# GpSimd splits the row maxima, and the sign moves into the key stack's constant rows

## The chip, the cores and the metric

The kernel runs on one core of a Trainium2 chip. Its time is the device time of one execution in microseconds; the profile is one execution taken by the hardware profiler. The engines go by these names: PE is TensorE (PEld its weight loads), DVE is VectorE, ACT is ScalarE, POOL is GpSimd, SP is SyncE.

## The reference

The input is 16 sequences of 256 tokens with 128 channels, all float32. After a layer normalization each sequence goes through two transformer layers, then through a normalization and an addition to the input; all 4096 tokens then go through a router to 32 experts with a capacity of 160 tokens, and are normalized and added again. The part that matters here is the attention of each layer (16 heads of 8 channels):

```python
att = jnp.einsum('bhqd,bhkd->bhqk', q, k) * scale
att = jnp.where(allowed[None, None], att, neg_inf)
att = jax.nn.softmax(att, axis=-1)
y = jnp.einsum('bhqk,bhkd->bhqd', att, v)
```

The softmax subtracts each query row's largest score before the exponential.

## The kernel before, in words

An **item** is one sequence in one layer; there are 32. Items are pipelined: in one step (`step(w)`, present on each engine) seven items stand at different stages. `next` has its row maxima made, `cur` its transposed scores, exponentials and weighting, `post` its attention output, `last` its feed-forward part, `final` the last normalization of a sequence, `router` the input of the router, `pre`, `raw` and `proj` the input normalizations and the projection. From the ninth item on, a step with a final item takes turns with a step that has a router and a raw item.

Scores are products of bfloat16 stacks: the rows of the query stack `q_stack` and the key stack `k_stack` hold three-way split parts of q and k, mask rows, and three rows from ROW_MAX on. On the query side these three rows hold the split row maxima, on the key side a constant.

For head j of 16, TensorE makes the row scores of `next` (`row_blocks`, L962, into `sm_ps`, two slots), of which VectorE takes the maxima (L779, `maxes`); and the transposed scores of `cur` (`column_blocks`, L970 to L972, into `st_ps`, two slots), which ScalarE exponentiates (L872). The heads are handled in two halves of eight, g = 0 and g = 1.

The path of the maxima of one half: VectorE splits the 128x16 float32 maxima, negated, into three bfloat16 parts (`minus_max`, L748, L750, L753, L755, each waiting for the one before); TensorE transposes them (`turn_maxima`, L996); VectorE copies the result to `nm_rows` (`minus_max_rows`, L762); SyncE writes them into the query stack (`max_rows`, L573); and TensorE's transposed scores of that half wait for them (at j = 0 or j = 8). The half g = 0 of `next` is split by VectorE after its maximum of head 8, transposed by TensorE at j = 9, copied at j = 10. The half g = 1 of `cur` is split after the next step's first maximum, transposed at j = 2, copied at j = 3.

Each engine works through its instructions in the order written; semaphores tie the engines. TensorE's order within a step is written out by hand: after the transposition at j = 2 come the q and k projection (L1057), at j = 3 the transposition of the raw attention output (L1070), at j = 5, 9 and 13 the weighting with v (L984), at j = 8 the first feed-forward product (L1093), at j = 12 the second (L1105), at j = 15 the output projection (L1128). VectorE ends its step by adding that (L845) and making the statistics of the sum (`mv_post`).

GpSimd's order in a step: remainder of q and k (L654, waits for ScalarE's L908 and L909), a bias addition (L658), the third part (L661), the normalization of `router` (lines L631, L633, L638, L641 in turn, as in every normalization), that of `final` with scale and shift (L669, L671), those of `raw` and `pre` (`project_in`), the second one of `final`, and last the one of `post`, which waits for `mv_post`, and a bias addition (L689).

After the steps, a tail routes the tokens, scatters them, runs the experts and gathers.

Of the kernel before, what the change touches and what calls it, by code (L numbers as in the profile page):

```python
# [20 lines left out]
ALU = mybir.AluOpType  # L21
# [21 lines left out]
ROW_MAX = 113  # L43
# [8 lines left out]
def constants():  # L52

    q = np.arange(T)
    qrows = np.zeros((P, T), np.float32)
    krows = np.zeros((P, T), np.float32)
    for j in range(N_MASK):
        qrows[ROW_MASK + j, [3 * j, P + 1 + 3 * j]] = 1.0
        krows[ROW_MASK + j] = np.where(q < P, np.where(q > 3 * j, BIG, 0.0), np.where(q > P + 1 + 3 * j, BIG, 0.0))
    qrows[ROW_ALL] = (q % 3 == 0) & (q < P)  # L60
    krows[ROW_ALL] = np.where(q >= P, BIG, 0.0)
    krows[ROW_MAX:ROW_MAX + 3] = 1.0
    plain = np.zeros((P, P), np.float32)
    plain[ROW_MAX:ROW_MAX + 3] = 1.0
    krows = np.concatenate([krows, plain], axis=1)
    ident = np.eye(P, dtype=np.float32)
    tri = np.triu(np.ones((P, P), np.float32))
    rev = np.tile(E - np.arange(E, dtype=np.float32), (P, 1))

    order = np.arange(P).reshape(2, 2, 4, HD).transpose(0, 2, 1, 3).reshape(-1)  # L70
    perm = np.eye(P, dtype=np.float32)[:, order]
    dump = DUMP + np.arange(NT, dtype=np.float32)[None, :] * P + np.arange(P, dtype=np.float32)[:, None]
    return {"qrows": qrows, "krows": krows, "ident": ident, "tri": tri, "rev": rev, "dump": dump, "perm": perm}
# [53 lines left out]
def _build(nc, ctx, ins, out):  # L127
# [13 lines left out]
    def due(value):  # L141


        return value > 0
# [468 lines left out]
    @block.gpsimd  # L613
    def _(pool):
        pool.memset(zero[:, :], 0.0).then_inc(sem("zeroed"), 1)
        pool.memset(eps_mh[:, :, 0:1], EPS).then_inc(sem("eps"), 1)
        pool.memset(eps_mh[:, :, 1:2], -0.5).then_inc(sem("eps"), 1)
        for p in range(2):
            pool.memset(vpad[p][:, :, :, :], 0.0).then_inc(sem("v_zero"), 1)
        pool.wait_ge(sem("v_zero"), 2)  # L620
        for p in range(2):
            for u in range(2):
                pool.memset(vpad[p][:, :, :, :].rearrange("p t (s u) c -> p (t s) u c", u=2)[:, :, u, 16 + u:17 + u],
                            1.0).then_inc(sem("v_ones"), 1)
        pool.wait_ge(sem("eps"), 2)
        pool.wait_ge(sem("scratch"), 1)

        def rstd(key, o, count):

            pool.wait_ge(sem(f"mv_{key}"), count)  # L630
            pool.tensor_tensor(rs[key][:, :, 0:1], mv[key][:, :, 1:2], eps_mh[:, :, 0:1], ALU.add).then_inc(sem(f"ve_{key}"), 1)  # L631
            pool.wait_ge(sem(f"ve_{key}"), o + 1)
            pool.tensor_tensor(rs[key][:, :, 1:2], rs[key][:, :, 0:1], eps_mh[:, :, 1:2], ALU.pow).then_inc(sem(f"rs_{key}"), 1)  # L633

        def normalize(key, o, count, dst, src, done):

            rstd(key, o, count)
            pool.tensor_tensor(dst, src, mv[key][:, :, 0:1].to_broadcast([P, 2, P]), ALU.subtract).then_inc(sem(f"sub_{key}"), 1)  # L638
            pool.wait_ge(sem(f"sub_{key}"), o + 1)
            pool.wait_ge(sem(f"rs_{key}"), o + 1)  # L640
            pool.tensor_tensor(dst, dst, rs[key][:, :, 1:2].to_broadcast([P, 2, P]), ALU.mult).then_inc(sem(done), 1)  # L641

        def project_in(item):
            if due(item.o):
                pool.wait_ge(sem("hn_mm"), item.o)
            normalize("proj", item.o, 2 * item.o + 2, hn[:, :, :], tiles(x_of(XR, item.b)), "hn")

        def step(w):
            if w.proj is not None:
                o = w.proj.o  # L650
                pool.wait_ge(sem("qk32"), o + 1)
                if due(o):
                    pool.wait_ge(sem("part1"), o)
                pool.tensor_tensor(rest[:, :], qk32[:, :], parts[:, 0, :], ALU.subtract).then_inc(sem("rest"), 1)  # L654
            if w.post is not None:
                a = w.post
                pool.wait_ge(sem("setup_bo"), L)
                pool.tensor_tensor(tiles(x_of(XR, a.b)), tiles(x_of(XR, a.b)), bo_row[a.l][:, :, :], ALU.add).then_inc(sem("bo_add"), 1)  # L658
            if w.proj is not None:
                pool.wait_ge(sem("part1"), w.proj.o + 1)  # L660
                pool.tensor_tensor(parts[:, 2, :], rest[:, :], parts[:, 1, :], ALU.subtract).then_inc(sem("parts"), 1)  # L661
            if w.router is not None:
                f = w.router.b
                normalize("f3", f, 2 * f + 2, tiles(x_of(XR, f)), tiles(x_of(XO, f)), "xt")
            if w.final is not None:
                f = w.final.b
                normalize("f1", f, 2 * f + 2, fin[:, :, :], tiles(x_of(XR, f)), "f1_norm")
                pool.wait_ge(sem("f1_norm"), f + 1)
                pool.tensor_tensor(fin[:, :, :], fin[:, :, :], lnf[:, 0:1, :].to_broadcast([P, 2, P]), ALU.mult).then_inc(sem("f1_g"), 1)  # L669
                pool.wait_ge(sem("f1_g"), f + 1)  # L670
                pool.tensor_tensor(fin[:, :, :], fin[:, :, :], lnf[:, 1:2, :].to_broadcast([P, 2, P]), ALU.add).then_inc(sem("f1_b"), 1)  # L671
            if w.pre is not None and not w.pre_waits:
                if w.raw is not None:
                    r = w.raw.b
                    normalize("raw", r, 2 * r + 2, tiles(x_of(XR, r)), tiles(x_of(XO, r)), "x_inner")
                project_in(w.pre)
            if w.final is not None:
                f = w.final.b
                normalize("f2", f, 2 * f + 2, fin[:, :, :], fin[:, :, :], "f2_norm")
                pool.wait_ge(sem("f2_norm"), f + 1)  # L680
                pool.tensor_tensor(tiles(x_of(XO, f)), tiles(x_of(XO, f)), fin[:, :, :], ALU.add).then_inc(sem("x_attn"), 1)
            if w.pre is not None and w.pre_waits:
                project_in(w.pre)
            if w.post is not None:
                a = w.post
                if due(a.o):
                    pool.wait_ge(sem("hn2_mm"), a.o)
                normalize("post", a.o, 2 * a.o + 2, hn2[:, :, :], tiles(x_of(XR, a.b)), "hn2")
                pool.tensor_tensor(tiles(x_of(XR, a.b)), tiles(x_of(XR, a.b)), b2_row[a.l][:, :, :], ALU.add).then_inc(sem("b2_add"), 1)  # L689

        run_steps(pool, step)
        pool_tail(pool)


    @block.vector
    def _(dve):
# [40 lines left out]
        for l in range(L):  # L737
            dve.wait_ge(sem("wo_order_mm"), L)
            dve.tensor_copy(wo[l][:, :], mb_ps[:, l * P:(l + 1) * P]).then_inc(sem("w_order"), 1)
        def minus_max(item, g):  # L740

            c = 2 * item.o + g
            m = maxes[item.p][:, 8 * g:8 * g + 8, :].rearrange("p h t -> p (h t)")
            dve.wait_ge(sem("maxed"), 16 * item.o + 8 * g + 8)
            if due(c - 1):
                dve.wait_ge(sem("nm_mm"), c - 1)
            n = nm_parts[:, g]
            dve.tensor_scalar(n[:, 0, :], m, -1.0, None, ALU.mult).then_inc(sem("nm0"), 1)  # L748
            dve.wait_ge(sem("nm0"), c + 1)
            dve.scalar_tensor_tensor(out=nm_rest[:, 0, :], in0=m, scalar=-1.0, in1=n[:, 0, :],  # L750
                                     op0=ALU.mult, op1=ALU.subtract).then_inc(sem("nm1"), 1)
            dve.wait_ge(sem("nm1"), c + 1)
            dve.tensor_copy(n[:, 1, :], nm_rest[:, 0, :]).then_inc(sem("nm2"), 1)  # L753
            dve.wait_ge(sem("nm2"), c + 1)
            dve.tensor_tensor(n[:, 2, :], nm_rest[:, 0, :], n[:, 1, :], ALU.subtract).then_inc(sem("nm_parts"), 1)  # L755

        def minus_max_rows(item, g):
            c = 2 * item.o + g
            dve.wait_ge(sem("nm_mm"), c + 1)
# [14 lines left out]
        def step(w):  # L774
            for j in range(H):
                if w.next is not None:
                    o = w.next.o
                    dve.wait_ge(sem("sm_mm"), 16 * o + j + 1)
                    dve.tensor_reduce(maxes[w.next.p][:, j, :], sm_ps[j % 2][:, :, :], AX.X, ALU.max).then_inc(sem("maxed"), 1)  # L779
                if j == 0 and w.cur is not None:  # L780
                    minus_max(w.cur, 1)
                if j == 1 and w.router is not None:
                    f = w.router.b
                    dve.wait_ge(sem("x_attn"), f + 1)
# [35 lines left out]
                    dve.tensor_copy(parts[:, 1, :], rest[:, :]).then_inc(sem("part1"), 1)  # L820
                if j == (11 if w.raw is not None else 7) and w.pre is not None and not w.pre_waits:
                    project_stats(w.pre)
                if j == 8 and w.next is not None:
                    minus_max(w.next, 0)
                if j == 10 and w.next is not None:
                    minus_max_rows(w.next, 0)
                if j == 12 and w.final is not None:
# [329 lines left out]
```

## Time and profile before

| | us |
|---|---|
| median of 3 runs | 1010.34 |
| lowest and highest | 1009.6, 1011.45 |
| the profiled execution | 1007.14 |
| its span, first to last instruction | 1005.3 |

Busy shares of the span are averages over start, the steps (from about 70 to 830 us) and the tail. A timeline row gives the start from the span's beginning, the duration, the engine, the line and what is written from what; in square brackets the idle time of the engine just before, and who ended it. The granted clock is TensorE's, 1.00 being its full 2.4 GHz.

### The profile page before, as it was taken

How to read it: one execution, taken by the hardware profiler on the slowest of the kernel's cores; microseconds unless marked ns; L12 is line 12 of the kernel's file. 1: busy time of each engine (PE TensorE's matmuls, PEld its weight loads, DVE VectorE, ACT ScalarE, POOL GpSimd, SP SyncE). 2: the span in 40 equal slices, each digit the busy share in tenths (PEclk: the TensorE clock that was granted, in tenths of full speed). 3: DMA queues.
4: the chain of work that ended last, by engine and by line, in shares of the span. 5: the costliest groups of instructions: out<-in, count | busy, mean ns of one | idle time of the engine just before them, and what ended most of it. 6: DMA issues, size and time to landing. Idle time of an engine off the chain costs nothing.

```text
span 1005.3 us, 19481 instructions
## 1 busy us (share of the span) xinstructions
PE 726.2 (72%) x6571; PEld 513.5 (51%) x6572; DVE 621.3 (62%) x1776; ACT 580.6 (58%) x1147; POOL 483.4 (48%) x765
## 2 busy tenths in 40 slices
PE   0137897888888989988998888989888764019700
PEld 0114465656566666666666666666565553019600
DVE  0346676757777767787777767878776226304445
ACT  0514576767776667777777777777867522003323
POOL 2123333434555554656565554656453674740074
PEclk9997999999999999999999999999999876558955
DMA  4152245552222222322222222223220000143224
GB/s 106 31 147 70 73 161 156 147 147 74 69 61 76 66 62 61 76 66 62 80 62 61 78 64 66 74 64 81 73 65 27 2 1 0 52 104 82 57 62 105
DMA packets 82723, 74.67 MB, mean 74 GB/s; under 512 B 26048, under 2 KB 70080, under 8 KB 82624
## 3 DMA queue, kind: packets, MB, share of 16 engines
q1 hardware_dynamic: 80576, 69.23, 26.4%
q0 software_dynamic: 2048, 4.20, 1.6%
q8 instruction: 53, 0.87, 0.4%
q14 instruction: 46, 0.38, 0.1%
HBM read 47.38 MB, written 25.23 MB: 72 GB/s over the span
## 4 chain that ended last, share of the span: by engine, by line
PE 51%; DVE 9%; POOL 9%; DMA 8%; issue 8%; ACT 8%; SPq 6%; POOLq 0%; ACTq 0%; DVEq 0%
PE pv_ps L984 10%; PE sm_ps L962 7%; PE ma_ps L1105 6%; DVE maxes L779 4%; PE st_ps L972 4%; POOL xbuf_d L283 3%; PE st_ps L970 3%; POOL probs L288 3%; PE mb_ps L1057 3%; PE sm_ps L515 3%; PE ma_ps L1093 3%; DMA q_stack<-nm_rows 2%; DMA k_stack<-k_parts_d 2%; SPq L550 2%; PE mb_ps L1093 2%
## 5 line engine op out<-in xcount | busy, mean ns | idle before, releaser
L779 DVE TENSOR_REDUCE maxes<-sm_ps 128x2 f32<-128x512 f32 x512 | 336.9, 679 | 75.5 <-PE sm_ps L962 72.8
L872 ACT ACTIVATE probs<-st_ps 128x512 f32<-128x512 f32 x512 | 290.5, 600 | 147.8 <-PE st_ps L972 144.8
L962 PE MATMUL sm_ps<-k_stack,q_stack 113*128 113x256 bf16 x1024 | 196.6, 279 | 60.9 <-DVE maxes L779 40.4
L970 PE MATMUL st_ps<-q_stack,k_stack 116*128 116x128 bf16 x512 | 114.7, 224 | 45.0 <-ACT probs L872 28.5
L962 PEld LDWEIGHTS sm_ps<-k_stack,q_stack 113*128 113x128 bf16 x1024 | 89.0, 98 | 100.9 <-DVE maxes L779 70.2
L984 PE MATMUL pv_ps<-probs,v_pad 128*32 128x256 f32 x2048 | 138.8, 389 | 0.2 <-ACT probs L872 0.2
L972 PE MATMUL st_ps<-q_stack,k_stack 116*128 116x256 bf16 x512 | 138.7, 274 | 0.0
L971 PE MATMUL st_ps<-q_stack,k_stack 116*128 116x128 bf16 x512 | 112.3, 219 | 0.0
L970 PEld LDWEIGHTS st_ps<-q_stack,k_stack 116*128 116x128 bf16 x512 | 50.3, 98 | 88.7 <-ACT probs L872 50.8
L654 POOL TENSOR_TENSOR rest<-qk,parts 128x512 f32<-128x512 f32 x32 | 37.0, 1156 | 114.2 <-ACT parts L909 114.2
L631 POOL TENSOR_TENSOR rs_post<-mv_post,eps_mh 128x2 f32<-128x2 f32 x32 | 6.3, 196 | 177.3 <-DVE mv_post L705 177.3
L1105 PE MATMUL ma_ps<-w,gel 128*128 128x128 f32 x512 | 76.9, 315 | 2.2 <-ACT gel L925 2.2
L984 PEld LDWEIGHTS pv_ps<-probs,v_pad 128*32 128x32 f32 x2048 | 53.7, 110 | 48.2 <-ACT probs L872 13.4
L1105 PEld LDWEIGHTS ma_ps<-w,gel 128*128 128x128 f32 x512 | 74.0, 230 | 4.3 <-ACT gel L925 3.7
L288 POOL DMA_INDIRECT probs<-ybuf_d,slot_out x32 | 30.9, 965 | 69.3 <-issue 69.3
L845 DVE TENSOR_TENSOR x_inner<-ma_ps,x_inner 128x256 f32<-128x256 f32 x32 | 13.6, 425 | 75.7 <-PE ma_ps L1128 75.7
L971 PEld LDWEIGHTS st_ps<-q_stack,k_stack 116*128 116x128 bf16 x512 | 50.9, 99 | 10.4
L404 DVE TENSOR_TENSOR rest<-sm_ps,qk 128x160 f32<-128x160 f32 x32 | 10.4, 326 | 63.6 <-ACT qk L310 63.6
L972 PEld LDWEIGHTS st_ps<-q_stack,k_stack 116*128 116x128 bf16 x512 | 49.7, 97 | 0.0
L925 ACT ACT_TABLE_LOAD x31 | 39.8, 1283 | 15.0 <-PE ma_ps L1093 14.9
L661 POOL TENSOR_TENSOR parts<-rest,parts 128x512 bf16<-128x512 f32 x32 | 37.0, 1156 | 15.4 <-DVE parts L820 15.4
L838 DVE TENSOR_TENSOR x_inner<-ma_ps,x_inner 128x256 f32<-128x256 f32 x32 | 13.6, 425 | 49.1 <-PE ma_ps L1105 49.1
(171 smaller groups left out, 1498.3 us busy)
## 6 DMA issues: line engine op xcount, KB each, us to landing
k_stack<-k_parts_d SPq DMA_DIRECT2D x64, 144.0 KB
q_parts_d<-parts SPq DMA_DIRECT2D x32, 192.0 KB, 2.1
k_parts_d<-parts SPq DMA_DIRECT2D x32, 192.0 KB, 2.6
q_stack<-q_parts_d SPq DMA_DIRECT2D x64, 96.0 KB
k_stack<-k_parts_d SPq DMA_DIRECT2D x64, 96.0 KB
q_stack<-q_parts_d SPq DMA_DIRECT2D x64, 64.0 KB
k_parts_d<-parts SPq DMA_DIRECT2D x32, 96.0 KB, 2.7
k_stack<-k_parts_d SPq DMA_DIRECT2D x64, 48.0 KB
```

The costliest lines, as they stand in the source:

```text
L288: pool.indirect_dma_start(yg[:, n, :], None, ybuf_d, bass.IndirectOffsetOnAxis(ap=slot_out[:, n:n + 1], axis=0)).then_inc(sem(f"y_in{n // ...
L654: pool.tensor_tensor(rest[:, :], qk32[:, :], parts[:, 0, :], ALU.subtract).then_inc(sem("rest"), 1)
L779: dve.tensor_reduce(maxes[w.next.p][:, j, :], sm_ps[j % 2][:, :, :], AX.X, ALU.max).then_inc(sem("maxed"), 1)
L872: act.activation(probs[:, j % 8, :], st_ps[j % 2][:, :, :].rearrange("p a b -> p (a b)"), ACT.Exp, scale=SCALE).then_inc(sem("exp"), 1)
L925: act.activation(gel[:, c, :], src[:, (c % 2) * T:(c % 2 + 1) * T], ACT.Gelu, bias=cols[:, 7 + c, a.l:a.l + 1]).then_inc(sem("gelu"), 1)
L962: last = pe.matmul(bank[:, a, :], qst[item.p][rows, h, a * P:(a + 1) * P], kst[item.p][rows, h, a * P:a * P + T], start=True, stop=True)
L970: pe.matmul(bank[:, 0, 0:P], k[rows, h, 0:P], q[rows, h, 0:P], start=True, stop=True)
L971: pe.matmul(bank[:, 0, P:T], k[rows, h, T:KW], q[rows, h, P:T], start=True, stop=True)
L972: return pe.matmul(bank[:, 1, :], k[rows, h, P:T], q[rows, h, :], start=True, stop=True)
L984: last = pe.matmul(pv_ps[32 * g:32 * g + 32, s * T:(s + 1) * T], vpad[item.p][:, t, 8 * s + 2 * g + u, :], probs[:, h % 8, t * T:(t + 1) * T],
L1093: last = pe.matmul(bank[:, c * T:(c + 1) * T], w1[a.l][:, (2 * m + c) * P:(2 * m + c + 1) * P], h2T[:, :], start=True, stop=True)
L1105: last = pe.matmul(ma_ps[:, t * P:(t + 1) * P], gel[:, c, t * P:(t + 1) * P], w2[e.l][:, c, :], start=(c == 0), stop=(c == NCH - 1))
```

## The change

The split goes from VectorE (`minus_max`) to GpSimd (`split_max`), in the same four steps. It no longer negates: the constant rows of the key stack are -1 in place of 1. On GpSimd the half g = 1 of `cur` is split first in a step, the half g = 0 of `next` after the work for `final` and ahead of that for `raw` and `pre`. Transposition, copy and transfer stay where they were.

```diff
--- before.py
+++ after.py
@@ -59,9 +59,9 @@
         krows[ROW_MASK + j] = np.where(q < P, np.where(q > 3 * j, BIG, 0.0), np.where(q > P + 1 + 3 * j, BIG, 0.0))
     qrows[ROW_ALL] = (q % 3 == 0) & (q < P)
     krows[ROW_ALL] = np.where(q >= P, BIG, 0.0)
-    krows[ROW_MAX:ROW_MAX + 3] = 1.0
+    krows[ROW_MAX:ROW_MAX + 3] = -1.0
     plain = np.zeros((P, P), np.float32)
-    plain[ROW_MAX:ROW_MAX + 3] = 1.0
+    plain[ROW_MAX:ROW_MAX + 3] = -1.0
     krows = np.concatenate([krows, plain], axis=1)
     ident = np.eye(P, dtype=np.float32)
     tri = np.triu(np.ones((P, P), np.float32))
@@ -640,12 +640,30 @@
             pool.wait_ge(sem(f"rs_{key}"), o + 1)
             pool.tensor_tensor(dst, dst, rs[key][:, :, 1:2].to_broadcast([P, 2, P]), ALU.mult).then_inc(sem(done), 1)
 
+        def split_max(item, g):
+
+            c = 2 * item.o + g
+            m = maxes[item.p][:, 8 * g:8 * g + 8, :].rearrange("p h t -> p (h t)")
+            pool.wait_ge(sem("maxed"), 16 * item.o + 8 * g + 8)
+            if due(c - 1):
+                pool.wait_ge(sem("nm_mm"), c - 1)
+            n = nm_parts[:, g]
+            pool.tensor_copy(n[:, 0, :], m).then_inc(sem("nm0"), 1)
+            pool.wait_ge(sem("nm0"), c + 1)
+            pool.tensor_tensor(nm_rest[:, 0, :], m, n[:, 0, :], ALU.subtract).then_inc(sem("nm1"), 1)
+            pool.wait_ge(sem("nm1"), c + 1)
+            pool.tensor_copy(n[:, 1, :], nm_rest[:, 0, :]).then_inc(sem("nm2"), 1)
+            pool.wait_ge(sem("nm2"), c + 1)
+            pool.tensor_tensor(n[:, 2, :], nm_rest[:, 0, :], n[:, 1, :], ALU.subtract).then_inc(sem("nm_parts"), 1)
+
         def project_in(item):
             if due(item.o):
                 pool.wait_ge(sem("hn_mm"), item.o)
             normalize("proj", item.o, 2 * item.o + 2, hn[:, :, :], tiles(x_of(XR, item.b)), "hn")
 
         def step(w):
+            if w.cur is not None:
+                split_max(w.cur, 1)
             if w.proj is not None:
                 o = w.proj.o
                 pool.wait_ge(sem("qk32"), o + 1)
@@ -669,6 +687,8 @@
                 pool.tensor_tensor(fin[:, :, :], fin[:, :, :], lnf[:, 0:1, :].to_broadcast([P, 2, P]), ALU.mult).then_inc(sem("f1_g"), 1)
                 pool.wait_ge(sem("f1_g"), f + 1)
                 pool.tensor_tensor(fin[:, :, :], fin[:, :, :], lnf[:, 1:2, :].to_broadcast([P, 2, P]), ALU.add).then_inc(sem("f1_b"), 1)
+            if w.next is not None:
+                split_max(w.next, 0)
             if w.pre is not None and not w.pre_waits:
                 if w.raw is not None:
                     r = w.raw.b
@@ -737,23 +757,6 @@
         for l in range(L):
             dve.wait_ge(sem("wo_order_mm"), L)
             dve.tensor_copy(wo[l][:, :], mb_ps[:, l * P:(l + 1) * P]).then_inc(sem("w_order"), 1)
-        def minus_max(item, g):
-
-            c = 2 * item.o + g
-            m = maxes[item.p][:, 8 * g:8 * g + 8, :].rearrange("p h t -> p (h t)")
-            dve.wait_ge(sem("maxed"), 16 * item.o + 8 * g + 8)
-            if due(c - 1):
-                dve.wait_ge(sem("nm_mm"), c - 1)
-            n = nm_parts[:, g]
-            dve.tensor_scalar(n[:, 0, :], m, -1.0, None, ALU.mult).then_inc(sem("nm0"), 1)
-            dve.wait_ge(sem("nm0"), c + 1)
-            dve.scalar_tensor_tensor(out=nm_rest[:, 0, :], in0=m, scalar=-1.0, in1=n[:, 0, :],
-                                     op0=ALU.mult, op1=ALU.subtract).then_inc(sem("nm1"), 1)
-            dve.wait_ge(sem("nm1"), c + 1)
-            dve.tensor_copy(n[:, 1, :], nm_rest[:, 0, :]).then_inc(sem("nm2"), 1)
-            dve.wait_ge(sem("nm2"), c + 1)
-            dve.tensor_tensor(n[:, 2, :], nm_rest[:, 0, :], n[:, 1, :], ALU.subtract).then_inc(sem("nm_parts"), 1)
-
         def minus_max_rows(item, g):
             c = 2 * item.o + g
             dve.wait_ge(sem("nm_mm"), c + 1)
@@ -777,8 +780,6 @@
                     o = w.next.o
                     dve.wait_ge(sem("sm_mm"), 16 * o + j + 1)
                     dve.tensor_reduce(maxes[w.next.p][:, j, :], sm_ps[j % 2][:, :, :], AX.X, ALU.max).then_inc(sem("maxed"), 1)
-                if j == 0 and w.cur is not None:
-                    minus_max(w.cur, 1)
                 if j == 1 and w.router is not None:
                     f = w.router.b
                     dve.wait_ge(sem("x_attn"), f + 1)
@@ -820,8 +821,6 @@
                     dve.tensor_copy(parts[:, 1, :], rest[:, :]).then_inc(sem("part1"), 1)
                 if j == (11 if w.raw is not None else 7) and w.pre is not None and not w.pre_waits:
                     project_stats(w.pre)
-                if j == 8 and w.next is not None:
-                    minus_max(w.next, 0)
                 if j == 10 and w.next is not None:
                     minus_max_rows(w.next, 0)
                 if j == 12 and w.final is not None:
```

## Rows read from the trace of the kernel before

**Rows 1.** The page's part 1: busy us, share of the span, instructions.

```profile
PE 726.2 (72%) x6571; PEld 513.5 (51%) x6572; DVE 621.3 (62%) x1776; ACT 580.6 (58%) x1147; POOL 483.4 (48%) x765
```

**Rows 2.** Chain of waits, 514 to 520 us: start us, us, piece.

```profile
517.38 0.93 PE mb_ps L1057 x4
```

**Rows 3.** Timeline, VectorE and TensorE: start us, us, engine, line, operation.

```profile
515.86 0.17 DVE L748 TENSOR_SCALAR nm_parts<-maxes 128x16 bf16<-128x16 f32 x1
516.48 0.62 DVE L755 TENSOR_TENSOR nm_parts<-nm_rest,nm_parts 128x16 bf16<-128x16 f32 x1
...
517.15 0.23 PE L996 MATMUL mt_ps<-identb,nm_parts 128*128 128x128 bf16 x1
```

**Rows 4.** Source line L962: its idle time, us and times.

```profile
  DVE maxes L779: 110.6, 203
```

**Rows 5.** Groups of GpSimd: count, busy us, mean ns, idle before, releaser.

```profile
L633 POOL TENSOR_TENSOR rs_post<-rs_post,eps_mh 128x2 f32<-128x2 f32 x32 | 22.3, 696 | 2.5
L638 POOL TENSOR_TENSOR hn<-x_inner,mv_post 128x256 f32<-128x256 f32 x32 | 19.6, 612 | 0.0
L631 POOL TENSOR_TENSOR rs_post<-mv_post,eps_mh 128x2 f32<-128x2 f32 x32 | 6.3, 196 | 177.3 <-DVE mv_post L705 177.3
L616 POOL MEMSET eps_mh<- 128x2 f32 x1 | 0.1, 103 | 0.0
```

**Rows 6.** Timeline, GpSimd, 515 to 520 us.

```profile
515.51 0.20 POOL L631 TENSOR_TENSOR rs_post<-mv_post,eps_mh 128x2 f32<-128x2 f32 x1 [5.57 <-DVE mv_post L705]
515.78 0.70 POOL L633 TENSOR_TENSOR rs_post<-rs_post,eps_mh 128x2 f32<-128x2 f32 x1
517.71 0.73 POOL L689 TENSOR_TENSOR x_inner<-x_inner,b_row 128x256 f32<-128x256 f32 x1
519.98 1.15 POOL L654 TENSOR_TENSOR rest<-qk,parts 128x512 f32<-128x512 f32 x1 [1.54 <-ACT parts L909]
```

**Rows 7.** Source line L753: duration ns min, median, max.

```profile
L753 DVE CAST nm_parts<-nm_rest x64: 174/175/592, 72.7 to 779.2; 128x16 bf16<-128x16 f32 x64
```

**Rows 8.** Timeline at the first and the last of 30 items.

```profile
126.57 0.72 POOL L689 TENSOR_TENSOR x_inner<-x_inner,b_row 128x256 f32<-128x256 f32 x1
...
126.44 0.22 PE L996 MATMUL mt_ps<-identb,nm_parts 128*128 128x128 bf16 x1
...
781.20 0.73 POOL L689 TENSOR_TENSOR x_inner<-x_inner,b_row 128x256 f32<-128x256 f32 x1
...
779.59 0.23 PE L996 MATMUL mt_ps<-identb,nm_parts 128*128 128x128 bf16 x1
```

**Rows 9.** Timeline in a step with a final item, 500 to 504 us.

```profile
502.94 0.75 POOL L671 TENSOR_TENSOR fin<-fin,lnf 128x256 f32<-128x256 f32 x1
...
503.44 0.23 PE L996 MATMUL mt_ps<-identb,nm_parts 128*128 128x128 bf16 x1
```

**Rows 10.** Timeline in a step with router and raw, 525 to 530 us.

```profile
525.40 0.63 POOL L641 TENSOR_TENSOR x_inner<-x_inner,rs_f 128x256 f32<-128x256 f32 x1
527.60 0.61 POOL L641 TENSOR_TENSOR x_inner<-x_inner,rs_raw 128x256 f32<-128x256 f32 x1
...
527.10 0.23 PE L996 MATMUL mt_ps<-identb,nm_parts 128*128 128x128 bf16 x1
...
529.15 0.47 DVE L700 BATCH_NORM_STATS2 bn_proj<-x_inner 128x6 f32<-128x128 f32 x2
```

**Rows 11.** Windows, line L1105 alone: PE, PEld busy, granted clock, DMA share.

```profile
426.00:448.00 22.00, 1.95 (x16) 1.87 (x16) 1.00 0.26 71
493.60:517.10 23.50, 3.40 (x16) 3.42 (x16) 0.93 0.26 64
```

**Rows 12.** Windows, all engines: busy of each, granted clock, DMA share.

```profile
200.00:204.00 4.00, 1.09 (x11) 0.74 (x10) 1.26 (x2) 1.35 (x4) 2.67 (x5) 0.96 0.53 152
204.00:208.00 4.00, 4.00 (x19) 2.98 (x21) 1.36 (x6) 2.41 (x4) 0.00 (x0) 0.61 0.29 68
```

**Rows 13.** Timeline, TensorE, 157 us.

```profile
157.17 0.22 PE L970 MATMUL st_ps<-q_stack,k_stack 116*128 116x128 bf16 x1 [2.68 <-DMA q_stack<-nm_rows]
```

## The prediction

> **What bounds the kernel now.** First the busy shares: VectorE 62%, GpSimd 48% of the span [rows 1]. Each is an average, so a saving on VectorE is worth nothing until some wait is seen to end with it. Second the chain of waits in the steady part: it runs through TensorE's score blocks, its 128x128 products and the maxima, and around 517 us it passes from the row scores straight into the q and k projection, L1057 [rows 2]. Between those two, in TensorE's order, stands the transposition of the split maxima (L996). So the question is when the split is ready, seen from TensorE at j = 2 (second half of the current item) and j = 9 (first half of the next).
>
> At j = 2 of a typical step VectorE's last split instruction ends at 517.10 and the transposition starts at 517.15 [rows 3]. TensorE is there at almost the same moment: the split is only just in time. Anything later is a stall, because TensorE takes its instructions in order: q and k projection, three of ScalarE's jobs, the copies to the DRAM stacks and all scores of the step stand behind L996.
>
> **The change, part by part.** *The sign.* The constants are -1 in place of 1, and the split parts +m in place of -m. Same shapes, same count of instructions, products equal: 0 us, and no cover is needed.
>
> *Removed from VectorE.* Two splits an item, 64 in all, four instructions each. One split at 515.86 takes until 517.10, 1.24 us. Is it on the path? At j = 2 it is just level with TensorE [rows 3]; at j = 9 TensorE is still at the weighting (L984) when VectorE is done. What TensorE waits for on VectorE is the maxima reductions, 110.6 us in 203 waits before L962 [rows 4], and those behind j = 9 are four row blocks in a row, two slots deep, each held by a 0.68 us reduction; no split stands among them. I take the gain as 0. Bounds: nothing, and 0.9 us a step (rivals).
>
> *Added to GpSimd: the price of one split.* The trace has no 128x16 instruction there. The nearest are 128x2 at 196 ns (L631) and 128x256 at 612 ns (L638) [rows 5]; the straight line between gives 196 + 14 x 416/254 = 219 ns. Each waits for the one before: L631 ends at 515.71, L633 starts at 515.78 [rows 6], 0.07 to 0.08 us. Four instructions and three handoffs: 0.88 + 0.23 = 1.11 us; handoff to TensorE 0.05 [rows 3]: 1.15 us. From below, a 128x2 memset of 103 ns: 0.69 us. From above, the power instruction on 128x2, 696 ns [rows 5]: 3.1 us. I take 1.15, since subtraction and copy are plain operations like L631 and L638. The Trainium skill (GPSIMD Engine Reference, Engine selection) holds that one-input work is about as fast on GpSimd as on VectorE and two-input work half as fast. By it, worked out as an estimate from VectorE's 0.175 us (L753) [rows 7], a split is 2 x 0.175 + 2 x 0.35 + 0.28 = 1.33 us, 0.18 us more, and the sum below would be 7 us higher. These rows cannot tell the two apart.
>
> *Moved: where the second-half split now stands.* This is the main term. In GpSimd's order it comes at the head of step w, behind the previous step's last work, the normalization after attention (L631, L633, L638, L641) and the bias addition L689. That chain starts only when VectorE has the statistics of the attention output, the very last thing of the step: L631 at 515.51, L689 ends at 518.44 [rows 6]. TensorE has the transposition at 517.15. So parts arrive at 518.44 + 1.15 = 519.59, **2.44 us late**. The same difference, L689's end less L996's start, is over the 30 items that have such a predecessor 0.85 us in the first (127.29 - 126.44) and 2.34 us in the last (781.93 - 779.59) [rows 8]; 22 of the 30 are 1.24 to 1.30, seven more 0.57 to 0.98. Their sum is 35.6 us; with 30 x 1.15 = 34.5 this is **+70 us**. Does anything hide it? The start of GpSimd's chain hangs on wo_mm, the end of TensorE's step; from there to L996 nothing else is scheduled that could shift. What follows (rest at L654, 519.98 after 1.54 us idle [rows 6]) hangs on the projection behind L996 and moves with it. VectorE and ScalarE run dry in the meantime.
>
> *Moved: the first-half split.* It stands behind the chain of `final` up to L671, and ahead of `pre`. In steps with a final item L671 ends at 503.69, 0.25 us after TensorE wants the parts [rows 9]; + 1.15 is 1.40 us late, in 11 steps: **+15 us**. In the steps between, GpSimd gets there at 526.03 (L641), 1.07 us ahead of 527.10 [rows 10]: 0.08 us late, +1 us. Behind the split in the same queue wait `raw` and `project_in`. `raw` now ends at 528.21 and would end at 529.36, while VectorE wants it at 529.15 [rows 10]: 0.2 us in 11 steps, +2 us, since the next maxima stand behind it. The rest is covered by GpSimd's wait for mv_post, 177 us in 32 times, 5.5 us a step [rows 5]. SyncE issues the same transfers in the same places; nm_rows moves with TensorE, no queue is passed.
>
> *The clock.* In a step at full clock the second product of the feed-forward part (L1105) takes 1.95 us, in the slow ones 3.40 [rows 11]. The granted clock over such a step is 0.93 in place of 1.00. Around a longer wait: 1.09 us busy out of 4 in 200 to 204, then a clock of 0.61 in 204 to 208 [rows 12]. The level falls from 2.4 to 1.2 GHz for a short stretch. Ten falls lie in the 30 steps now. The change adds a wait of 2.4 us to each step, in a few a second one of 1.4. A similar wait of 2.68 us at 157.17 [rows 13] saw no fall behind it, the one before 204 did: one in two. So 15 new falls by 1.45 us: **+22 us**, between 0 and 44. The Trainium skill (TensorE: Matmul & The Clock Gate, The HAM clock gate) says the same in kind: activity releases the throttle, idleness restores it; taken strictly it leans to the upper end of this term.
>
> *Hidden behind other stalls.* In two early items TensorE waits 2.7 us or more at j = 8 for stacks behind SyncE's big transfers [rows 13]; those swallow a stall each: -5 us.
>
> **Sum.** 70 + 15 + 1 + 2 + 22 - 5 = +105 us. The profiled execution took 1007.1 (span 1005.3 and 1.8 around it), so 1112; the median of the runs shown, 1010.3, is 3.2 above it: **1115 us**.
>
> **Rivals.**
> 1. *TensorE's other waits swallow part.* It waits 0.5 to 0.8 us at several places of a step. If these hung on work done before L996, about 2.2 us a step would vanish and the loss with it: 1115 - 66 = 1049. For: waits exist. Against: what is waited for (exp behind the projection, reductions behind j = 9) comes behind L996. 0.07.
> 2. *No new clock falls* (the waits stay too short or the work around too dense): 1115 - 22 = 1093, in my range. 0.18.
> 3. *Small GpSimd instructions cost 0.65 to 0.7 us*, through software or because VectorE's operands hold them up. VectorE's L753 stretches from 0.17 to 0.59 us at times [rows 7], L755 at 516.48 to 0.62 while GpSimd runs [rows 3]; the same on GpSimd is +0.45 x 4 = 1.8 us a split, in 41 late splits +74: 1189. Against: GpSimd's own durations are steady through VectorE's work. The Trainium skill (Advanced Engine Details and Errata, Mode Summary) says that VectorE's second port is shared with GpSimd and the two block each other; L755 agrees on VectorE's side, no row shows it on GpSimd's. 0.06.
> 4. *Faster.* VectorE's 1.24 us at j = 0 and j = 8 was pacing the reductions after all, and GpSimd's parts come before TensorE wants them. Then TensorE's waits for maxima (110.6 us, 3.5 a step) shrink by a quarter, 0.9 us: 1010 - 28 = 982. It decides at the point where L689 ends over 1.15 us before L996; in the rows it ends 0.6 to 2.3 after. 0.03.
> 5. *Nothing measurable*, both effects equal: 0.01.
> My forecast itself, including the clock, 0.65.
>
> **Range and chances.** Own bounds: the cheap split -0.46 x 41 = -19, no new falls -22: 1074; up by a dearer split (0.2 to 0.3 x 41 = 10) and all 30 falls (22): 1147. To leave out no more than 2 in 10 I widen a little toward rival 1: 1068 to 1150. A measurement here can tell about 0.2% (2 us) from no change. Faster 0.03, same 0.01, slower 0.96.
>
> **What would show it.** In the profile after: L996's wait now on GpSimd, some 2.4 us in nearly each step at j = 2 and 1.4 in final steps at j = 9; GpSimd's four small instructions right behind L689, together near 1.1 us; L654 still right behind ScalarE's parts; step length up from 22 to near 25 us; VectorE's busy time down by some 70 us without profit; more stretches at half clock. I am wrong if GpSimd's split ends before TensorE's row scores of j = 2, if the small instructions take 0.1 or 0.7 us, or if the waits at j = 12 and 13 shrink by what L996 gains.

## The result and the profile after

The changed kernel takes 1103.41 us in the median of 4 runs (1102.09 to 1105.89), the kernel before beside it 1009.97. The ratio is 1.0936, 95% interval 1.0897 to 1.0975: slower by 93 us in the medians, 94.5 by the ratio. The profiled execution took 1102.09 us with a span of 1099.9, 95.0 and 94.6 us more than before.

The page's part 1 of the kernel after, and the engines' shares in the chain that ended last:

```profile
PE 752.7 (68%) x6571; PEld 531.5 (48%) x6572; DVE 561.0 (51%) x1520; ACT 583.1 (53%) x1147; POOL 533.2 (48%) x1021
```

```profile
PE 39%; POOL 24%; DVE 12%; issue 11%; ACT 6%; DMA 5%; SPq 3%; POOLq 0%; ACTq 0%; DVEq 0%
```

VectorE has lost 60 us of busy time (the prediction said some 70), GpSimd gained 50 [rows 1], and GpSimd holds a quarter of the chain. The timeline of a step with router and raw item, GpSimd first, then TensorE, then VectorE:

```profile
567.67 0.20 POOL L631 TENSOR_TENSOR rs_post<-mv_post,eps_mh 128x2 f32<-128x2 f32 x1 [3.94 <-DVE mv_post L725]
...
569.88 0.72 POOL L709 TENSOR_TENSOR x_inner<-x_inner,b_row 128x256 f32<-128x256 f32 x1
570.54 0.20 POOL L651 CAST nm_parts<-maxes 128x16 bf16<-128x16 f32 x1
570.82 0.22 POOL L653 TENSOR_TENSOR nm_rest<-maxes,nm_parts 128x16 f32<-128x16 f32 x1
571.11 0.20 POOL L655 CAST nm_parts<-nm_rest 128x16 bf16<-128x16 f32 x1
571.38 0.22 POOL L657 TENSOR_TENSOR nm_parts<-nm_rest,nm_parts 128x16 bf16<-128x16 f32 x1
574.49 1.16 POOL L672 TENSOR_TENSOR rest<-qk,parts 128x512 f32<-128x512 f32 x1 [2.89 <-ACT parts L908]
...
569.07 0.38 PE L961 MATMUL sm_ps<-k_stack,q_stack 113*128 113x256 bf16 x2
571.66 0.23 PE L995 MATMUL mt_ps<-identb,nm_parts 128*128 128x128 bf16 x1 [2.20 <-POOL nm_parts L657]
571.72 0.65 PE L1056 MATMUL mb_ps<-hT,wq 128*128 128x256 f32 x2
...
573.28 0.69 DVE L782 TENSOR_REDUCE maxes<-sm_ps 128x2 f32<-128x512 f32 x1 [2.43 <-PE sm_ps L961]
```

This is the picture of [rows 3, 6] with the four new instructions behind the bias addition (now L709). Read from the top: GpSimd's chain begins with the statistics at 567.67, the bias addition ends at 570.60, the parts are there at 571.60, and the transposition (now L995) starts at 571.66, 2.20 us after TensorE had run dry. The projection L1056 follows at once. VectorE waits 2.43 us for the next row scores, and the remainder of q and k (now L672) starts at 574.49, after 2.89 us idle in place of 1.54. ScalarE, too, has been idle for 2.86 us when the projection's result reaches it at 572.84.

All of TensorE's waits for the parts, in the view of waits (line, releaser: us in all, times, longest):

```profile
PE mt_ps L995 <- POOL nm_parts L657: 76.5, 45, 3.5
```

The four new instructions, in the view that groups them (busy us, mean ns, idle before):

```profile
L657 POOL TENSOR_TENSOR nm_parts<-nm_rest,nm_parts 128x16 bf16<-128x16 f32 x64 | 14.0, 219 | 5.1
L653 POOL TENSOR_TENSOR nm_rest<-maxes,nm_parts 128x16 f32<-128x16 f32 x64 | 14.0, 219 | 5.1
L651 POOL CAST nm_parts<-maxes 128x16 bf16<-128x16 f32 x64 | 12.7, 199 | 6.0 <-DVE maxes L782 6.0
L655 POOL CAST nm_parts<-nm_rest 128x16 bf16<-128x16 f32 x64 | 12.7, 198 | 4.1
```

And the first half, in a step with a final item: GpSimd's shift (now L689) and the last split instruction, then TensorE.

```profile
555.44 0.72 POOL L689 TENSOR_TENSOR fin<-fin,lnf 128x256 f32<-128x256 f32 x1
...
556.94 0.22 POOL L657 TENSOR_TENSOR nm_parts<-nm_rest,nm_parts 128x16 bf16<-128x16 f32 x1
...
557.22 0.23 PE L995 MATMUL mt_ps<-identb,nm_parts 128*128 128x128 bf16 x1 [1.48 <-POOL nm_parts L657]
```

Here TensorE waits 1.48 us at j = 9.

**Where the 95 us are.** Between VectorE's addition of the attention output and the transposition at j = 2 lay 3.00 us in a typical step before, now 5.35; over the 30 items from the third on these differences add up to 67.4 us. From there to the transposition at j = 9 a final-item step is 1.28 us longer without a change of clock: 11 steps, 14.1 us. In three early steps that piece became 0.6, 1.5 and 3.6 us shorter, where TensorE had waited for transfers; 0.2 in another: -5.9 us. What remains of the steps is 15 us, mostly in steps with products at the lower clock: 12 us of it lie between the transpositions at j = 2 and j = 9. The windows over the steps, before and after (TensorE, its loads, VectorE, ScalarE, GpSimd busy, then the granted clock):

```profile
100.00:790.00 690.00, 608.12 (x5833) 420.94 (x5832) 501.75 (x1367) 502.32 (x969) 358.48 (x587) 0.97 0.29 78
```

```profile
100.00:885.00 785.00, 638.04 (x5856) 440.59 (x5856) 445.92 (x1126) 503.04 (x967) 408.90 (x836) 0.94 0.26 69
```

The mean clock falls from 0.97 to 0.94. In the clock records there are 11 stretches at half clock between start-up and the last item's transposition at j = 2 before (one of them ahead of the 30 steps of the prediction), and 27 after. Of the 27, 12 begin near the transposition at j = 2, from 0.5 us ahead of it to 1.4 behind, where none of the 11 does; nearly all others begin behind the transposition at j = 9, like most of the old ones. These counts, here and below, are of one profiled execution each; a few stretches are twice as long as the rest and count once. The last 5.6 us arise in the first two items, where TensorE waits longer for transfers; below, a kernel without any split on GpSimd has the same scatter. The tail gives 1.4 us back. 67.4 + 14.1 - 5.9 + 15 + 5.6 - 1.4 = 94.8, against 94.6 between the two spans.

### The profile page after: what moved, and what is told of

Read it like the earlier page. It is cut to its first block, busy times and chain, and to the rows that moved or that the text cites. A ratio compares the mean times of both kernels' runs of the same rounds, so it can differ in the third digit from the quotient of the medians.

```text
span 1099.9 us, 19481 instructions
## 1 busy us (share of the span) xinstructions
PE 752.7 (68%) x6571; PEld 531.5 (48%) x6572; DVE 561.0 (51%) x1520; ACT 583.1 (53%) x1147; POOL 533.2 (48%) x1021
## 4 chain that ended last, share of the span: by engine, by line
PE 39%; POOL 24%; DVE 12%; issue 11%; ACT 6%; DMA 5%; SPq 3%; POOLq 0%; ACTq 0%; DVEq 0%
PE ma_ps L1104 6%; PE sm_ps L961 5%; PE pv_ps L983 5%; DVE maxes L782 4%; PE mb_ps L1056 3%; PE st_ps L971 3%; POOL xbuf_d L283 3%; POOL probs L288 3%; PE sm_ps L515 2%; PE st_ps L969 2%; PE ma_ps L1127 2%; POOL rs_post L633 2%; POOL parts L679 2%; POOL x_inner L709 2%; SPq L550 2%
## 5 line engine op out<-in xcount | busy, mean ns | idle before, releaser
L961 PE MATMUL sm_ps<-k_stack,q_stack 113*128 113x256 bf16 x1024 | 205.9, 290 | 63.2 <-DVE maxes L782 42.0
L971 PE MATMUL st_ps<-q_stack,k_stack 116*128 116x256 bf16 x512 | 144.6, 286 | 0.0
L961 PEld LDWEIGHTS sm_ps<-k_stack,q_stack 113*128 113x128 bf16 x1024 | 91.8, 102 | 107.7 <-DVE maxes L782 73.4
L969 PE MATMUL st_ps<-q_stack,k_stack 116*128 116x128 bf16 x512 | 117.7, 230 | 37.1 <-ACT probs L871 18.5
L970 PE MATMUL st_ps<-q_stack,k_stack 116*128 116x128 bf16 x512 | 116.1, 227 | 0.0
L672 POOL TENSOR_TENSOR rest<-qk,parts 128x512 f32<-128x512 f32 x32 | 37.1, 1158 | 157.3 <-ACT parts L908 157.3
L969 PEld LDWEIGHTS st_ps<-q_stack,k_stack 116*128 116x128 bf16 x512 | 52.0, 101 | 74.3 <-ACT probs L871 32.3
L1104 PEld LDWEIGHTS ma_ps<-w,gel 128*128 128x128 f32 x512 | 76.7, 237 | 4.9 <-ACT gel L924 4.2
L907 ACT ACTIVATE qk<-mb_ps,cols 128x256 f32<-128x256 f32 x64 | 30.4, 475 | 82.7 <-PE mb_ps L1056 82.7
L995 PE MATMUL mt_ps<-identb,nm_parts 128*128 128x128 bf16 x64 | 15.0, 234 | 76.7 <-POOL nm_parts L657 76.5
L970 PEld LDWEIGHTS st_ps<-q_stack,k_stack 116*128 116x128 bf16 x512 | 52.7, 103 | 13.1 <-issue 2.0
L995 PEld LDWEIGHTS mt_ps<-identb,nm_parts 128*128 128x128 bf16 x64 | 6.3, 98 | 99.0 <-POOL nm_parts L657 95.9
L844 DVE TENSOR_TENSOR x_inner<-ma_ps,x_inner 128x256 f32<-128x256 f32 x32 | 13.6, 425 | 76.2 <-PE ma_ps L1127 76.2
L971 PEld LDWEIGHTS st_ps<-q_stack,k_stack 116*128 116x128 bf16 x512 | 51.8, 101 | 0.0
L679 POOL TENSOR_TENSOR parts<-rest,parts 128x512 bf16<-128x512 f32 x32 | 37.1, 1159 | 24.1 <-DVE parts L821 24.1
```

Of the source, the lines that this page charges most:

```text
L961: last = pe.matmul(bank[:, a, :], qst[item.p][rows, h, a * P:(a + 1) * P], kst[item.p][rows, h, a * P:a * P + T], start=True, stop=True)
L969: pe.matmul(bank[:, 0, 0:P], k[rows, h, 0:P], q[rows, h, 0:P], start=True, stop=True)
L970: pe.matmul(bank[:, 0, P:T], k[rows, h, T:KW], q[rows, h, P:T], start=True, stop=True)
L971: return pe.matmul(bank[:, 1, :], k[rows, h, P:T], q[rows, h, :], start=True, stop=True)
L1104: last = pe.matmul(ma_ps[:, t * P:(t + 1) * P], gel[:, c, t * P:(t + 1) * P], w2[e.l][:, c, :], start=(c == 0), stop=(c == NCH - 1))
```

## The experiments

The first question was whether the loss is a matter of place, the splits standing behind late work in GpSimd's queue, or of GpSimd's doing them at all. Ratios are against the kernel before in the same comparison, whose median was 1010 to 1013 us.

**Second half early** (half 1 split at the end of the step, ahead of the wait for mv_post):

```diff
 def step(w):
-    if w.cur is not None:
-        split_max(w.cur, 1)
...
+    if w.next is not None:
+        split_max(w.next, 1)
     if w.post is not None:
         normalize("post", ...)
```

> The changed kernel with one call moved: GpSimd splits half 1 of the next item at the end of the step, before it waits for mv_post, and not behind the post normalization. Theory (place in GpSimd's queue): the wait of TensorE at j = 2 for nm_parts, 2.2 us in nearly every step, goes, 67 us in all, and some of the new clock falls with it: 1020 to 1036 us, ratio to the kernel before 1.01 to 1.025. Rival A (GpSimd's split costs by itself, through its instructions or the shared port, wherever it stands): stays above 1080. Rival B (another wait takes the place at j = 2, such as TensorE's own or nm_rows): 1060 or so.

Measured 1026.24 us, ratio 1.0119 (1.0038 to 1.0199). One moved call gives back some 80 of the 94 us, with the same instructions on the same engines. The view of source line L995 gives the idle time before it that ended with the parts (us, times; weight loads and products are counted apart, so that a stall stands in it about twice), first of the changed kernel, then of this one:

```profile
  POOL nm_parts L657: 172.5, 99
```

```profile
  POOL nm_parts L657: 36.4, 34
```

**Both early** (in addition, in final-item steps the first half is split behind the normalization, before scale and shift):

```diff
     normalize("f1", ...)
+    if w.next is not None:
+        split_max(w.next, 0)
...
-if w.next is not None:
+if w.next is not None and w.final is None:
     split_max(w.next, 0)
```

> As the kernel with half 1 early, and in steps with a final item half 0 of the next item is split right after the final normalization's product, before its scale and shift. Theory: TensorE's wait at j = 9, 1.3 us in 11 steps, goes too; VectorE's relief by 64 splits is worth nothing: 1005 to 1015 us, the same as before within 0.5%. Rival (the relief of VectorE is worth its 0.9 us a step once the parts are early): 980 to 990.

Measured 1013.06 us, ratio 1.0013 (0.9983 to 1.0043); the waits are down to

```profile
  POOL nm_parts L657: 9.9, 24
```

With the splits where nothing waits for them the change is worth nothing: neither loss nor gain. The rival's 982 us for a relieved VectorE fall.

**One half alone.** Half 1 on GpSimd and half 0 on VectorE, and the reverse, each in the place that it has in the change or had before. The edit of the first; in the second the calls are those with w.cur, 1, and VectorE's stands at j = 0; in both, the remainder `nm_rest` has a slot for each half, so that the two engines do not share one:

```diff
-if w.next is not None:
-    split_max(w.next, 0)
...
+if j == 8 and w.next is not None:
+    split_on_vector(w.next, 0)
```

> Half 1 split on GpSimd as in the change, half 0 on VectorE after head 8 as before (without the negation). Theory: the whole 67 us at j = 2 stay and most new clock falls with them, the 14 us at j = 9 go: 1080 to 1095. Rival (the two halves matter alike, since the number of GpSimd splits sets the cost): 1057.

Measured 1073.3 us, ratio 1.0577 (1.0491 to 1.0663).

```profile
  POOL nm_parts L657: 122.8, 60
  DVE nm_parts L771: 9.3, 15
```

> Half 0 split on GpSimd as in the change, half 1 on VectorE after head 0 as before (without the negation). Theory: 11 steps with a final item lose 1.3 us at j = 9, little else: 1020 to 1030. Rival (both halves alike): 1057. If VectorE's relief at j = 8 were worth something, below 1015.

Measured 1038.99 us, ratio 1.0208 (1.0112 to 1.0304).

```profile
  POOL nm_parts L657: 37.1, 35
```

```profile
100.00:825.00 725.00, 624.70 (x5856) 432.25 (x5856) 474.30 (x1249) 504.16 (x970) 382.66 (x708) 0.95 0.29 75
```

The rival of equal halves falls: 5.8% against 2.1%. But both times lie outside what was expected, the first 7 us below, the second 9 above. Half 1 alone has 15 stretches at half clock, only 4 more than before: by its trace the pieces from the addition to the transposition at j = 2 are 66.9 us longer than before, and some 5 us are hidden in early steps, which leaves 62 where 58 (by the ratio) to 61 (by the medians) were measured. The theory had put most of the new clock falls here, and that failed: with the same waits at j = 2 as in the changed kernel, most of its new falls are gone. Half 0 alone has 18 stretches, and 7 more at the price found below would be some 7 us of the 9. That the clock matters there, the four runs of this one kernel show as well: three had a granted clock of 0.885 to 0.888 over the span and took 1038 to 1040 us, the fourth 0.900 and 1027.58. The two alone add up to 7.9%, together they cost 9.4%, with 27 stretches: the clock term is no sum of parts.

**The sign alone** (both splits on VectorE as copy and subtraction, constants at -1):

```diff
-dve.tensor_scalar(n[:, 0, :], m, -1.0, None, ALU.mult).then_inc(sem("nm0"), 1)
+dve.tensor_copy(n[:, 0, :], m).then_inc(sem("nm0"), 1)
...
-dve.scalar_tensor_tensor(out=nm_rest[:, 0, :], in0=m, scalar=-1.0, in1=n[:, 0, :],
-                         op0=ALU.mult, op1=ALU.subtract).then_inc(sem("nm1"), 1)
+dve.tensor_tensor(nm_rest[:, g, :], m, n[:, 0, :], ALU.subtract).then_inc(sem("nm1"), 1)
```

> Both splits back on VectorE in their old places, but without the negation: a copy and a subtraction in place of the multiplication by -1 and the fused one, with the constant rows at -1. Theory: the sign costs nothing, 1005 to 1015 us, within 0.3% of the kernel before. Rival (the -1 rows or the changed VectorE forms matter, for instance a two-operand subtraction held up longer by GpSimd): 1015 to 1030.

Measured 1012.05 us, ratio 0.9982 (0.9948 to 1.0016): the sign is free, within what can be told.

**VectorE's relief alone** (the kernel before, its split cut to the first of four instructions; second and third part left out):

```diff
-dve.tensor_scalar(n[:, 0, :], m, -1.0, None, ALU.mult).then_inc(sem("nm0"), 1)
+dve.tensor_scalar(n[:, 0, :], m, -1.0, None, ALU.mult).then_inc(sem("nm_parts"), 1)
-dve.wait_ge(sem("nm0"), c + 1)
...
-dve.tensor_tensor(n[:, 2, :], nm_rest[:, 0, :], n[:, 1, :], ALU.subtract).then_inc(sem("nm_parts"), 1)
```

> The kernel before with VectorE's split cut to its first instruction; the second and third part of the maxima are left out (zero). VectorE is relieved of 192 of 256 instructions, and the parts are there 0.9 us earlier. Theory (relief of VectorE is worth nothing, TensorE is there only 0.02 to 0.05 us before the parts): within 0.3% of the kernel before, 1003 to 1013 us. Rival (VectorE's load paces the reductions): 980 to 990.

Measured 1012.99 us, ratio 1.0012 (0.9977 to 1.0048). 192 instructions less on VectorE and the parts 0.9 us earlier bring nothing. Before L996's counterpart there is still idle time, now mostly not for the parts (releaser: us, times):

```profile
  issue: 11.9, 29
  DVE nm_parts L748: 2.2, 4
```

The first items bear on the 5.6 us: here, too, the first item's transposition at j = 2 starts at 88.27 us, against 84.71 before and 87.65 in the changed kernel. The second item's starts at 112.89, against 105.58 before and 111.20 in the changed kernel; with the sign alone it is 109.42. The profile of the kernel before has the quickest start of all the runs, so the 5.6 us are scatter of the start and not the change.

**The wait filled with work** (the changed kernel, 18 transpositions of the identity into unused columns ahead of the wait at j = 2):

```diff
+if g == 1 and item.o >= 2:
+    for _ in range(18):
+        pe.transpose(mt_ps[:, 1, 2 * P:3 * P], identb[:, :], identb[:, :])
 pe.wait_ge(sem("nm_parts"), c + 1)
```

> The changed kernel, with 18 transpositions of the identity into unused columns put on TensorE ahead of its wait for half 1 (from the third item on). They do nothing but fill the 2.2 us wait with work. If the new clock falls come from these waits, most go and with them 10 to 20 us: 1083 to 1093. If the falls come from the waits at j = 9 to 13 instead, little changes: 1098 to 1104. If the filling does not fit into the wait, slower than 1104, with a busier TensorE and no wait left.

Measured 1089.94 us, ratio 1.0768 (1.0704 to 1.0832): 540 useless instructions make the kernel 13.5 us faster by the medians, 17 by the ratios. In the timeline the filling ends before the parts come, and the window over the steps shows the clock back at the level of before:

```profile
564.47 1.17 PE L994 MATMUL mt_ps<-identb 128*128 128x128 bf16 x18
566.84 0.23 PE L998 MATMUL mt_ps<-identb,nm_parts 128*128 128x128 bf16 x1 [1.20 <-POOL nm_parts L657]
```

```profile
100.00:875.00 775.00, 646.87 (x6396) 457.83 (x6393) 446.97 (x1126) 503.24 (x969) 408.77 (x836) 0.97 0.28 70
```

11 stretches at half clock are left of 27, and none of them begins near j = 2. So 16 of them cost 13.5 to 17 us, 0.8 to 1.1 us each. The other runs agree: the granted clock over the whole span is 0.903 to 0.907 in the four with filling, 0.879 to 0.888 in the four without.

**A shorter split** (two instructions on GpSimd in place of four; the third part is left out and the second is the rounded remainder):

```diff
-pool.tensor_tensor(nm_rest[:, 0, :], m, n[:, 0, :], ALU.subtract).then_inc(sem("nm1"), 1)
-pool.wait_ge(sem("nm1"), c + 1)
-pool.tensor_copy(n[:, 1, :], nm_rest[:, 0, :]).then_inc(sem("nm2"), 1)
-pool.wait_ge(sem("nm2"), c + 1)
-pool.tensor_tensor(n[:, 2, :], nm_rest[:, 0, :], n[:, 1, :], ALU.subtract).then_inc(sem("nm_parts"), 1)
+pool.tensor_tensor(n[:, 1, :], m, n[:, 0, :], ALU.subtract).then_inc(sem("nm_parts"), 1)
```

> The changed kernel with GpSimd's split cut to two instructions: the third part of the maxima is left out, the second is the rounded remainder. Theory (each GpSimd instruction of the late splits lies on the path, 0.28 us with its handoff): 0.53 us less in 30 + 11 late splits, 22 us less, 1078 to 1085. Rival (the price of the split is hidden, only the queue's place costs): 1100 to 1104.

Measured 1063.89 us, ratio 1.0516 (1.0458 to 1.0573): 39 us less, where 22 were expected. The direction holds, each instruction is on the path, but the size doesn't fit the theory as it stood. The clock offered itself, 12 stretches in place of 27:

```profile
  POOL nm_parts L653: 110.5, 78
```

```profile
100.00:850.00 750.00, 617.01 (x5842) 423.40 (x5834) 444.95 (x1124) 503.10 (x968) 383.07 (x713) 0.97 0.28 72
```

**The shorter split with the wait filled** puts that to the test: the two-instruction split as above, and

```diff
+if g == 1 and item.o >= 2:
+    for _ in range(14):
+        pe.transpose(mt_ps[:, 1, 2 * P:3 * P], identb[:, :], identb[:, :])
```

> The changed kernel with GpSimd's split cut to two instructions (the third part of the maxima is left out, the second is the rounded remainder) and 14 filling transpositions ahead of TensorE's wait at j = 2. The two-instruction kernel came out 39 us faster where 22 were expected; by the clock it had 12 falls in place of 27, so 15 us of the 39 are ascribed to the clock. If so, there is little left for the filling: 1058 to 1066, against 14 us won by filling the changed kernel. If the 15 us had another source, the filling wins its 14 us here too: 1050 or less.

Measured 1058.53 us, ratio 1.0498 (1.0424 to 1.0572): the filling wins 5 us here by the medians (2 by the ratios) and not 14, with 5 stretches in place of 12. So the surplus of some 17 us was in the main the clock. The traces agree: from the third item's transposition at j = 2 to the last item's the two-instruction kernel takes 38.7 us less than the changed one, and the shorter waits themselves (29 at j = 2 and 11 at j = 9, 0.56 us each) are 22.4 of them. Waits shorter by a quarter or more took with them nearly all that the longer ones had cost in clock. Why so many falls go with so little is not shown.

**A version against both.** The filling at the place where the clock fell already before, ahead of the waits for maxima at heads 13 to 15, in the kernel before and in the one with both splits early:

```diff
+if h >= 13:
+    pe.wait_ge(sem("nm_rows"), 2 * k.o + 1)
+    for _ in range(5):
+        pe.transpose(mt_ps[:, 1, 2 * P:3 * P], identb[:, :], identb[:, :])
 if due(16 * k.o + h - 1):
     pe.wait_ge(sem("maxed"), 16 * k.o + h - 1)
```

> The kernel before with five transpositions of the identity into unused columns ahead of each of TensorE's last three waits for maxima (heads 13, 14, 15 of the next item), where its clock fell ten times. If those falls come from the thin work there and filling it keeps the clock, 10 falls of about 1 to 1.4 us go: 998 to 1003 us. If the filling comes in the way of the row scores, slower: 1012 to 1025.

Measured 1009.4 us, ratio 0.9981 (0.9946 to 1.0016): not to be told from the kernel before, and above the 998 to 1003 us expected. The falls went as intended: behind j = 9 the steps are 8.3 us shorter than before in the two traces. But the pieces from the addition to j = 2 are 9.0 us longer, 6.6 of them in the third item, behind the scattering start, and the rest here and there in later steps. How much of the win the filling itself took back is open.

> The kernel with both GpSimd splits early, with the same filling ahead of heads 13, 14, 15. Theory: it had 13 falls in its steps, they go: 998 to 1005 us; VectorE's relief still shows nothing beyond the kernel before with the same filling. Rival (with the clock held, the relief shows): 5 us or more below that one.

Measured 1006.04 us, ratio 0.995 (0.9921 to 0.998): faster than the kernel before by half a per cent, and than the changed one by 9%, and 1 us above the 998 to 1005 expected. The windows over the steps, of the one and the other:

```profile
100.00:790.00 690.00, 620.64 (x6282) 441.91 (x6280) 503.88 (x1365) 500.95 (x964) 355.86 (x583) 0.99 0.30 79
```

```profile
100.00:790.00 690.00, 620.28 (x6307) 444.14 (x6304) 447.17 (x1122) 502.59 (x966) 404.56 (x830) 0.99 0.30 79
```

Both hold the clock at 0.99 (4 and 3 stretches at half clock), but their intervals overlap, so whether VectorE's relief has any share in the last 3 us stays open.

## Why the prediction was right, and where it was off

The forecast was +105 us and 1115 us, with a range from 1068 to 1150; measured were 1103.41 us, 93 more in the medians and 95 more in the profiled execution. The main mechanism, parts that come too late by their place in GpSimd's queue, was right; of the 10 us that the sum is too high, 7 are the clock, 3 a term that did not come, 3 a split priced too dear and 1 each two smaller terms, and 4 us of start and tail, which no term named, go the other way.

- **Place in GpSimd's queue, second half: +70 us forecast, 67.4 measured.** The parts come behind the post normalization, and the one moved call (1026 us) shows that this is the cause. The price per split was put at 1.15 us with the handoff; from the bias addition's end to L995 it is 571.66 - 570.60 = 1.06, and 30 times this difference is the whole gap between 70 and 67.4. The two-operand instructions take the 219 ns of the straight line, the copies 198 to 199.
- The Trainium skill (GPSIMD Engine Reference, Engine selection) was weighed against this line, with 1.33 us a split. At 16 columns its factor of two for two-input work does not show: a subtraction takes 219 ns on GpSimd, and on VectorE before (L755) 174 ns at the least, 468 in the median. Its one-input rule is nearly met, a copy taking 198 ns on GpSimd and 175 on VectorE (L753). The line from neighbouring rows was nearer.
- **First half, final-item steps: +15 us forecast, 14.1 measured** (1.28 a step for 1.40).
- **Router and raw steps: +3 us forecast, none measured.** This term failed. Here are the third part of q and k before, and then, from the changed step above, the same and the raw item's normalization with VectorE's use of it:

```profile
522.65 1.16 POOL L661 TENSOR_TENSOR parts<-rest,parts 128x512 bf16<-128x512 f32 x1 [0.82 <-DVE parts L820]
```

```profile
576.71 1.16 POOL L679 TENSOR_TENSOR parts<-rest,parts 128x512 bf16<-128x512 f32 x1 [0.38 <-DVE parts L821]
...
582.66 0.61 POOL L641 TENSOR_TENSOR x_inner<-x_inner,rs_raw 128x256 f32<-128x256 f32 x1
...
583.52 0.47 DVE L720 BATCH_NORM_STATS2 bn_proj<-x_inner 128x6 f32<-128x128 f32 x2
```

GpSimd is done at 583.27, VectorE reads at 583.52, 11.9 us after the transposition at j = 2, against 12.0 before. During its wait VectorE had got ahead with its statistics (those of the raw item start 1.56 us before L995, where they started 1.71 us after L996), so the third part of q and k came earlier (L679 starts 5.05 us after L995; L661 before, 5.50 us after L996), and that gave GpSimd 0.4 us, more than the 0.08 and 0.2 that I had charged.
- **The clock: +22 us forecast, 14 to 17 measured.** This term was mis-sized in price, not in count: 15 new stretches were forecast and 16 came, but at 0.8 to 1.1 us each, not 1.45. The 1.45 was read from L1105 [rows 11], a product on which all wait, and for stretches there it holds: steps that gain or lose one differ by some 1.6 us behind j = 9. But 12 of the 27 now begin near the transposition at j = 2, and those steps are longer by 0.8 to 1.4 us up to j = 9, one by hardly anything: 12 us in all. Why they cost less is not tested; part of them may fall on work that ScalarE holds up anyway. The one-in-two came from a sample of two waits, and that it held was luck: the same waits at j = 2 without those at j = 9 bring only 4 new stretches, the two-instruction split 1.
- **Hidden in early steps: -5 forecast, -5.9 measured.** The start-up's 5.6 us were in no term and are scatter.
- **Removed from VectorE: 0 forecast.** Borne out twice, by both splits early (1.0013) and the one-instruction split (1.0012). **The sign: 0 forecast**, borne out by the sign alone (0.9982).
- **Rivals.** Swallowed waits (1049): only the early steps. No new clock falls (1093): refuted; with the wait filled the count is back at 11, and the time is 1090. Dear small instructions (1189): refuted by the groups. The means of the groups show no delay of GpSimd's instructions by VectorE's. Faster (982): refuted. Its price was also read too high: the 110.6 us of [rows 4] are 70.2 before weight loads and 40.4 before products, much of it the same stalls counted twice.

## What to carry to other kernels

Before work is moved to an engine that is "idle half the time", write down when that engine reaches it in its order and when the consumer's engine reaches the use; here 2.4 us too late in each of 30 steps cost 67 us, and the 64 splits taken off VectorE saved nothing that could be measured. If it is late, look for an earlier place in the same queue first, since inputs that are ready early let the call go ahead of a long wait. And price a stall on TensorE with the clock in it: here about a sixth of the loss was clock, and most of it disappeared with useless work in the gap.

## What was unexpected of the hardware

- On GpSimd a 128x16 copy from float32 to bfloat16 takes 198 to 199 ns and a 128x16 subtraction 219, against 196 for a 128x2 addition [rows 5]: eight times the columns cost 2 to 23 ns.
- The count of stretches at half clock is far from proportional to the wait: with waits of 2.2 us at j = 2 and 1.5 at j = 9 in final steps there are 27, with the shorter split and some 0.57 us less of each 12, against 11 with hardly a wait. Nor does it hang on one wait alone: with only those at j = 2, at full length, there are 15, with only those at j = 9 18.
